# Attention and mixture of experts: two of eight shared-expert batches made late and kept in SBUF

**Profile.** How to read it: one execution, slowest core, us unless ns; L and a number is a source line. 1 busy time by engine, 2 the same in 40 slices (tenths; PEclk the granted TensorE clock), 3 DMA queues, 4 the chain that set the end, 5 groups by cost and what they waited for, 6 DMA issues and landing times.

```text
span 511.6 us, 7374 instructions
## 1 busy us (share of the span) xinstructions
PE 438.1 (86%) x2246; PEld 359.2 (70%) x2246; DVE 440.5 (86%) x526; ACT 227.3 (44%) x544; POOL 276.5 (54%) x214
## 2 busy tenths in 40 slices
PE   1499997899898999999999997999999793819991
PEld 1488856785555788888888885888788672405981
DVE  5999569959981599989938996999799999999997
ACT  1146565734232555555646553555555342122131
POOL 2330004742341475888888888888887894344000
PEclk9999998999999999999999998999999997867996
DMA  8856715538245836982999299829983996699943
GB/s 298 300 214 193 211 41 184 167 97 233 82 145 185 226 96 174 262 221 79 260 269 244 90 251 250 234 85 246 267 227 86 273 263 189 223 299 365 359 154 136
DMA packets 44842, 104.59 MB, mean 204 GB/s; under 512 B 6849, under 2 KB 23490, under 8 KB 43782
## 3 DMA queue, kind: packets, MB, share of 16 engines
q1 hardware_dynamic: 38086, 86.56, 56.0%
q0 software_dynamic: 6720, 17.58, 12.4%
HBM read 35.95 MB, written 21.76 MB: 113 GB/s over the span
## 4 chain that ended last, share of the span: by engine, by line
PE 33%; POOL 23%; DVE 18%; issue 15%; DMA 6%; ACT 3%; SPq 1%; POOLq 0%; DVEq 0%
POOL acc L603 9%; PE bank_d L1041 8%; POOL routed L610 8%; PE bank_d L1032 7%; POOL xs L573 7%; PE bank_d L1102 5%; DMA w_e<-shared 3%; PE q_ps L1041 3%; DVE sco L897 2%; DMA xs<-normalised,reads 2%; PE bank_d L1037 1%; PE bank_d L1054 1%; DVE vslots L984 1%; DVE vslots L864 1%; DVE vslots L957 1%
## 5 line engine op out<-in xcount | busy, mean ns | idle before, releaser
L1032 PE MATMUL bank_d<-w_e,tile_f 128*128 x560 | 144.3, 380 | 0.1
L603 POOL TENSOR_TENSOR acc<-acc,vslots 128x1024 f32<-128x1024 f32 x42 | 100.1, 2383 | 54.2 <-DVE vslots L957 53.4
L1032 PEld LDWEIGHTS bank_d<-w_e,tile_f 128*128 128x128 f32 x560 | 96.6, 191 | 8.3 <-issue 0.3
L573 POOL DMA_INDIRECT xs<-normalised,reads x70 | 75.9, 1084 | 39.0 <-ACT tile_f L688 16.7
L610 POOL DMA_INDIRECT routed<-ys,writes x70 | 73.7, 1053 | 20.6 <-issue 19.8
L957 DVE TENSOR_TENSOR vslots<-vslots,prb_ps 128x1024 f32<-128x1024 f32 x42 | 50.6, 1211 | 21.3 <-DMA vslots<-v 21.3
L892 DVE TENSOR_TENSOR kslot<-q_ps,kslot 128x1024 f32<-128x1024 f32 x48 | 58.4, 1218 | 3.5 <-DMA kslot<-rows 3.5
L897 DVE TENSOR_REDUCE sco<-kslot 128x64 f32<-128x1024 f32 x48 | 57.4, 1211 | 0.0
L1030 PE MATMUL bank_d<-brow,tile_row 128*128 128x256 f32 x140 | 53.2, 380 | 1.5 <-ACT tile_f L688 1.0
L706 ACT ACTIVATE ys<-bank_d,slot_w 128x256 f32<-128x256 f32 x70 | 33.2, 474 | 39.7 <-PE bank_d L1032 39.7
L589 POOL TENSOR_TENSOR vslots<-vslots,cst 128x560 f32<-128x560 f32 x8 | 14.8, 1856 | 53.0 <-DVE vslots L864 53.0
(11 more groups left out here) (175 smaller groups left out, 862.1 us busy)
## 6 DMA issues: line engine op xcount, KB each, us to landing
kslot<-rows SPq DMA_DIRECT2D x24, 448.0 KB
vslots<-v SPq DMA_DIRECT2D x21, 448.0 KB
rows<-in_x SPq DMA_DIRECT2D x16, 512.0 KB, 9.0
normalised<-rows SPq DMA_DIRECT2D x8, 512.0 KB, 2.6
w_e<-routed SPq DMA_DIRECT2D x4, 1024.0 KB, 8.8
kslot<-rows SPq DMA_DIRECT2D x8, 504.0 KB
kslot<-rows SPq DMA_DIRECT2D x8, 480.0 KB
w_e<-in_w SPq DMA_DIRECT2D x2, 1792.0 KB, 10.7
```

What stands on the lines that cost most here:

```text
L573: pool.indirect_dma_start(xs[:, m % XR, :], None, xn_dram, bass.IndirectOffsetOnAxis(ap=reads[:, m:m + 1], axis=0), bounds_check=NT * P - ...
L603: pool.tensor_tensor(dst, dst, src, ALU.add).then_inc(pv_added[b % 2], 1)
L1032: mm = pe.matmul(o, left(c), right(c), start=False, stop=c == CH - 1)
```

**Starting point.**

| | before |
|---|---|
| time, median of 3 runs | 513.97 us |
| profiled execution: its time / its span | 513.42 / 511.6 us |
| TensorE matmul busy | 438.1 us, 86% |
| VectorE busy | 440.5 us, 86% |
| ScalarE busy | 227.3 us, 44% |
| GpSimd busy | 276.5 us, 54% |
| granted TensorE clock, mean | 0.959 |
| DMA | 104.59 MB, mean 204 GB/s |

**Reference program.**

```python
xn = layernorm(x)                                  # x is (8, 512, 256), float32
# attention: 16 heads of 16, each token sees itself and the tokens 1, 2, 4 ... 256 before it
s = attention(xn, W_qkv, b_qkv, fenwick_mask) @ W_proj + b_proj
# feed-forward: one shared expert for all tokens, the best two of seven routed experts per token
sh = gelu(xn @ sw1 + sb1) @ sw2 + sb2
routed = top2_softmax(xn @ gate_w.T + expert_bias) @ [gelu(xn @ rw1[e] + rb1[e]) @ rw2[e] + rb2[e]]
out = x + s * silu(sh + routed)
```

**Modification.** The shared rows of batches 6 and 7 (`LATE`) are no longer made beside the scores of batch 1 but beside the last scores: batch 6 before the fourth score sum of batch 7, batch 7 before the sixth. ScalarE evicts them straight into the SBUF places where `comb` expects them (`prod_a` and `prod_b`, free once the first four score sums of batch 7 are done), so neither is written to DRAM nor read back. The loads of routed rows swap two places, so that those of batch 1 land in `ys` and those of batch 2 in the upper half of the first expert weights; the loads of batches 2 and 3 then wait until the late shared rows have used the shared weights. Tile stages alongside batch 1 go from 15 to 20, alongside batch 3 from 70 to 65.

```diff
--- before.py
+++ after.py
@@ -152,9 +152,11 @@
     return out
 
 
-TILES_AT = {1: 3, 2: 13, 3: 14, 4: 14, 5: 13, 6: 13}
+TILES_AT = {1: 4, 2: 13, 3: 13, 4: 14, 5: 13, 6: 13}
 INPUTS_AT = {3: 2, 4: 1, 5: 1, 6: 1, 7: 1, 8: 2}
-SHARED_AT = {1: (2, 3, 4, 5, 6, 7)}
+SHARED_AT = {1: (2, 3, 4, 5)}
+
+LATE = (6, 7)
 
 
 def shared(b):
@@ -169,7 +171,8 @@
         main[at:at] = stages
 
     b = B - 1
-    place(("sred", b, HALF), ("gload", 0), ("gload", 1))
+    place(("sred", b, HALF), ("gload", 0), ("gload", 1), *shared(LATE[0]))
+    place(("sred", b, WHOLE + 1), *shared(LATE[1]))
     place(("sred", b, WHOLE + 3), ("gload", 2), ("gsum", 0, 0), ("gsum", 0, 1))
     place(("sred", b, ND - 2), ("gload", 3), ("gsum", 1, 0), ("gsum", 1, 1), ("band",))
     place(("pv", b - 1, ND - 2), ("gload", 4), ("gload", 6), ("gsum", 2, 0), ("gsum", 2, 1))
@@ -379,7 +382,7 @@
 
 
 
-            y = [w1_f[:, 0:2 * TC], w1_f[:, 2 * TC:4 * TC], flat(ys[:]), flat(kslot[:, 0:2]), flat(kslot[:, 2:4])]
+            y = [w1_f[:, 0:2 * TC], flat(ys[:]), w1_f[:, 2 * TC:4 * TC], flat(kslot[:, 0:2]), flat(kslot[:, 2:4])]
             g = [w2_f[:, i * TC:(i + 1) * TC] for i in range(4)] + [xs_f[:, TC:2 * TC], flat(acc[1][:]), prod[0][:], prod[1][:]]
             return (y[b % GS if b < 2 * GS else b - GS].rearrange("p (t k c) -> p t k c", t=TT, k=2), g[b],
                     rows_f[:, C + b * TC:C + (b + 1) * TC])
@@ -521,7 +524,7 @@
                         m = n - VS
                         sp.wait_ge(*sums(m // NSH, m % NSH + WHOLE))
                     shift(vslots[:, n % VS, :], vbuf[b % 2][:], DIST[i], v_in[n % VS])
-                if kind == "shdn":
+                if kind == "shdn" and a[0] not in LATE:
                     b, j = a
                     drained(sp, ("shdn", b, j))
                     sp.dma_start(shared_b[b, :, 2 * j:2 * j + 2, :], shb[j].rearrange("p (t c) -> p t c", c=C))\
@@ -537,13 +540,19 @@
                     if GS <= b < 2 * GS:
                         assert b - GS < OWN
                         drained(sp, ("gsum", b - GS, 0), ("gsum", b - GS, 1))
+                    if b == 2:
+
+                        drained(sp, ("shup", LATE[1], 0), ("shup", LATE[1], 1))
+                    if b == 3:
+                        drained(sp, ("shdn", LATE[1], 0), ("shdn", LATE[1], 1))
                     if b == 5:
                         drained(sp, ("mix", b, 0), ("mix", b, 1))
                     if b >= 2 * GS:
                         sp.wait_ge(sred_done, B * ND)
                     y, g, xo = comb(b)
                     sp.dma_start(y.rearrange("p t k c -> p (t k c)"), routed_b[b]).then_inc(g_in[b], 16)
-                    sp.dma_start(g, flat(shared_b[b])).then_inc(g_in[b], 16)
+                    if b not in LATE:
+                        sp.dma_start(g, flat(shared_b[b])).then_inc(g_in[b], 16)
                 if kind == "store":
                     b = a[0]
                     g = comb(b)[1].rearrange("p (t c) -> p t c", c=C)
@@ -655,6 +664,11 @@
                 if kind == "shdn":
                     b, j = a
                     src, free = full(act, stage)
+                    if b in LATE:
+
+                        act.wait_ge(sred_done, (B - 1) * ND + WHOLE)
+                        act.activation(comb(b)[1][:, j * T:(j + 1) * T], src[:], ACT.Copy).then_inc(free, 1)
+                        continue
                     if b:
                         act.wait_ge(sh_out[j], 16 * b)
                     act.activation(shb[j], src[:], ACT.Copy).then_inc(free, 1)
@@ -694,7 +708,7 @@
                     m = a[0]
                     src, free = full(act, stage)
                     if m < 2:
-                        act.wait_ge(sh_out[0], 16 * B)
+                        act.wait_ge(sh_out[0], 16 * (B - len(LATE)))
                     act.activation(hr_t[:, m % 2], src[:, 0:C], ACT.Copy).then_inc(free, 1)
                 if kind == "dn":
                     m = a[0]
@@ -702,7 +716,7 @@
                     if m >= YR:
                         act.wait_ge(y_out[m % YR], 16 * (m // YR))
                     elif m < 2:
-                        act.wait_ge(sh_out[1], 16 * B)
+                        act.wait_ge(sh_out[1], 16 * (B - len(LATE)))
                     act.activation(ys[:, m % YR], src[:, 0:C], ACT.Copy, scale=slot_w[:, m:m + 1]).then_inc(free, 1)
                 if kind == "gsum":
                     b, j = a
@@ -988,7 +1002,9 @@
                     b = a[0]
                     y, g, xo = comb(b)
                     rows_of = g.rearrange("p (t c) -> p t c", c=C)
-                    dve.wait_ge(g_in[b], 32)
+                    if b in LATE:
+                        drained(dve, ("shdn", b, 0), ("shdn", b, 1))
+                    dve.wait_ge(g_in[b], 16 if b in LATE else 32)
                     dve.tensor_tensor(y[:, :, 0, :], y[:, :, 0, :], y[:, :, 1, :], ALU.add).then_inc(added, 1)
                     dve.wait_ge(added, 2 * (b - OWN) + 1)
                     dve.tensor_tensor(rows_of, y[:, :, 0, :], rows_of, ALU.add).then_inc(added, 1)
```

**Estimate beforehand.** The prediction took TensorE to bound batch 1's stretch and the steady part, VectorE the last scores. Sum: 514.0 - 14.5 (early gain) + 0 (end) = 499.5 us, range 496.5 to 504.5.

**After the run.** The kernel now needs 2.8% less time.

The changed kernel takes 499.8 us (median of 4, 498.79 to 502.42) against 514.41 us for the kernel before (median of 4, 513.72 to 516.05): ratio 0.9719, 95% interval 0.9673 to 0.9765, a gain of about 14.5 us. The profiled execution took 500.37 us with a span of 498.6 us.

A forecast was written before the change was run, and what follows sets the result against it.

The forecast's parts named there:

- TensorE bounds the stretch of batch 1, and 16.9 us leave it: Beside batch 1's scores: TensorE makes one shared batch every 8.46 us; two of six leave, 16.9 us of its stream.
- The five tile stages that enter this stretch and leave batch 3's: Beside batch 1's scores: five tile stages add an estimated 4 us, but leave batch 3's stretch, so they cancel.
- The steady part starts and ends 13 to 16 us sooner: Behind batch 1's stretch: TensorE is the bound, so its gain mostly lives on and the steady part shifts 13 to 16 us.
- The late place is free: Beside the last scores: the 16.9 us of products return where TensorE is idle; the end keeps its length within 1.5 us.
- The first two row sums: Beside the last scores: these slip by some 5 us; the third waited 11.64 us for DRAM rows, ending the slip.
- Transfers that go away: Four transfers of 0.5 MB are dropped; not alone on the path, they were given 0 to 1 us.
- The slower way that the prediction named: Gathers and landing shifts swallow the early gain, late work delays row sums 5 to 6 us: about 519 us; slower, chance 0.03.

**Why the prediction was right.**

The main cause: beside the scores of batch 1 the kernel was bound by TensorE, and the change took two of six shared batches, 2 x 8.46 = 16.9 us of its stream, out of that stretch and put them where TensorE stood idle and VectorE set the pace. The stretch fell from 60.66 to 49.44 us, and the kernel from 514.41 to 499.8 us. With the same work also done in its old place, and the DRAM traffic still dropped, the kernel took 513.22 us, only 0.5% less than the kernel before instead of 2.8%. So 2.3 of the 2.8 per cent, about 12 us, hang on that work alone. That the forecast of 499.5 us came within 0.3 us is in part luck: its parts were off by some us each, and the changed kernel timed once more took 501.66 us.

**TensorE bounds the stretch of batch 1, and 16.9 us leave it: right.** Before the change, while the six shared batches ran (50.75 us), ScalarE was busy for 16.70 us and TensorE for 45.54 us, all but six waits of 0.87 us for Gelu. VectorE had ended its product at 158.3 us and waited 14.13 us for ScalarE's exponentials, which lay behind the shared evictions. After the change it ended at 154.6 and waited 6.62 us, now mostly behind tile work. The shared batches that are left still follow each other at 8.46 us (their up products start at 126.27, 134.73 and 143.19 us).

**The five tile stages that enter this stretch and leave batch 3's, "an estimated 4 us": right in size.** They put 6.7 instead of 2.1 us of tile work ahead of the queries of batch 2, 4.6 us more. Together with a stretch that began 1.1 us later this explains TensorE to a tenth: the queries started 16.9 - 4.6 - 1.1 = 11.2 us sooner, 11.3 measured (169.59 to 158.32). With the old tile counts in the changed kernel the scores of batch 2 started 3.5 us sooner still, and the time was 499.13 us: the moved stages are not part of the gain.

**"The steady part starts and ends 13 to 16 us sooner": the start was too generous, the end nearly right.** The scores of batch 2 started 10.2 us sooner, since the tile stages come off there and are paid back only beside batch 3 (52.98 to 50.16 us, 2.8 us). The last scores started 11.9 us sooner in one execution of the changed kernel and 15.7 us in another. The difference is mostly batch 4, 51.38 and 47.17 us, where TensorE waited 6.3 and 4.3 us for gathered tiles and VectorE 5.5 and 3.4 us for shifted values; these waits differ by some 2 us, and the rest of the 4.2 us was not traced. One profiled execution is thus good to some 4 us in this kernel; the medians carry the verdict.

**The late place is free: right, for the reason given.** The 16.9 us of late products did not lengthen the last stretch: 90.55 us before, 89.43 after. With these products left out altogether the kernel took 501.13 us, ratio 0.9705, no less than with them (0.9719 and 0.9722 in two timings). VectorE was busy 84.86 us of the stretch before and after, and waited for TensorE there for 0.93 us before and not at all after.

**The first two row sums "slip by some 5 us": mis-sized, without consequence.** The first slipped by 10.5 us and the second by 7.1, because all eight late stages stand ahead of them in TensorE's order and those of batch 7 wait for ScalarE's evictions of batch 6, which wait for VectorE's fourth score sum (ScalarE stood idle for 6.99 us there). The third sum waited for its rows in DRAM as before and came 0.8 us later, counted from the first score, so the slip ended there as forecast.

**Transfers that go away, "0 to 1 us": right as far as can be seen.** With the 2 MB of stores and loads put back into the changed kernel, the ratio was 0.9705: no loss that the intervals could show.

The slower way that the prediction named (gathers and shifts swallow the early gain, the late work pushes the row sums and the turned probabilities behind VectorE, 519 us) did not come about. Over the whole kernel TensorE waited 8.1 us for gathered tiles before and 11.1 after, VectorE 21.3 us for shifted values before and 17.2 after, so together no more. And after the sums slipped, the turned probabilities were not late. VectorE's first product with them came 53.4 us after the first score before and 52.2 us after.

What stays open is some 2.5 us of the 14.5: with the shared rows made both early and late, and no traffic for them, the kernel was still 0.5% faster than the kernel before. The kernel before with only the new tile counts was 0.34% faster (interval 0.1 to 0.6%), while the changed kernel with the old counts was, if anything, 0.5% faster than with the new. The two cannot both be a property of the counts alone.

**What to carry to other kernels.**

Read which engine bounds each stretch, not the kernel: with TensorE and VectorE both 86% busy, nothing seemed free, yet one stretch had VectorE waiting 14 us for TensorE's stream and another had TensorE idle for some 20 us under a VectorE that was busy nearly all the time (38.5 of 40 us). Work of the first engine that the second does not need can move, at the price of keeping its inputs and weights alive until then (here the loads into the weights' place had to wait for it) and of a destination that is free by that time. When transfers fall away together with work, put each back alone before crediting either.

**What the runs showed of the hardware.**

The late work also kept TensorE's clock up, which no term of the forecast had. Before, TensorE stood idle ahead of the first and third row sums, the granted clock of those ten microseconds was 0.60 and 0.58 (on the mean of the stretch; the two levels are 1.2 and 2.4 GHz), and a pair of row-sum products of 512 columns then took 2.05 and 2.04 us. After the change the clock was 1.00 from 409 to 449 us, and the first pair took 1.02 us at once; only the third sum, again behind a wait, began with pairs of 1.32, 1.92 and 1.69 us. With the late rows left out the gap, the clock of 0.68 and the 2.05 us were back. The Trainium skill, "TensorE: Matmul & The Clock Gate", Part 1, says that an idle array falls to 1.2 GHz and a busy one is given 2.4 GHz; the factor of two between these pairs agrees. The higher clock bought next to no time: in this last stretch VectorE waited for TensorE for only 0.93 us before the change and 0.50 us with the late rows left out, and not at all after the change.

Each switch of ScalarE between Gelu, Exp and Silu shows a table load of 1.28 us, also among the late work (at 435.56 us, ahead of the first row sum's eviction, where it was hidden under VectorE). At the end of batch 1's scores it is not hidden: in the changed kernel it stands right ahead of the exponentials that VectorE waits 6.62 us for.

```profile
158.71 0.38 ACT L706 ACTIVATE tile_f<-bank_d 128x256 f32<-128x256 f32 x1 [0.18 <-PE bank_d L1048]
159.11 1.28 ACT L678 ACT_TABLE_LOAD   x1
160.41 0.74 ACT L678 ACTIVATE ex<-ex 128x640 f32<-128x640 f32 x1
```

The Trainium skill, "ScalarE: Activation LUTs", What ACT_TABLE_LOAD costs, gives about 1283 ns for the load, and this trace agrees. The same section adds a drain of about 1380 ns to every switch; that does not show here, where the load begins 0.02 us after the work before it and the exponentials 0.02 us after the load.
